# A gated scan layer and a quantised FFN: the FFN in pairs of tiles, its second layer as seven block products

## The chip, the cores and the metric

The kernel runs on all 8 NeuronCores of one Trainium2 chip. Each core has 4 of the 32 batch rows (8192 rows of 1024 features, f32) and runs the same program without talking to the others. The metric is the device time of the slowest core in microseconds.

## What is computed

Both sub-layers have a residual and layernorms around them; `LN` has no weights.

```python
# layer 1: x1 = x + LN(attn(LN(x)))
u  = x @ W_in.T + b_in                 # 1024 -> 1024
h_t = exp(lambda_log) * h_{t-1} + gamma * u_t     # scan over 2048 steps
out = h @ W_out.T + b_out + x          # x here is LN(x)
# layer 2: y = x1 + LN(ffn(LN(x1)))
def quant_act(x):                      # per row
    scale = 127.0 / clip(max(abs(x)), EPS)
    return clip(round(x * scale), -128, 127) / scale
def quant_weight(w):                   # whole matrix: ternary
    s = clip(mean(abs(w)), EPS); return clip(round(w / s), -1, 1) * s
h = gelu(quant_act(x) @ quant_weight(w1).T)       # 1024 -> 4096
ffn = quant_act(h) @ quant_weight(w2).T           # 4096 -> 1024
```

After quantisation both FFN matmuls are products of small integers (activations within 127, weights -1, 0, 1) with scale factors outside.

## The kernel before

**Stage A** (64 tiles of 128 rows, in 16 blocks of 512 rows): layernorm, the `W_in` matmul, the scan on VectorE, the `W_out` matmul. Its result goes to a scratch tensor `aoscr` in HBM. Beside it the weights of the FFN are turned to ternary fp8 (`w1q`, `w2q`, VectorE, L621 and L624), the last of them near the end of the stage.

**Stage B**, the FFN, takes one tile of 128 rows at a time; every engine has its order written out by hand, by slots `s`. In slot `s` TensorE runs `ffn1(s)` (L542: 4 chunks of 1024 hidden columns, 16 matmuls of 512 columns each, into `psh[q % 3]`) and `ffn2(s-2)` (L562: 64 matmuls into `psf`).
- GpSimd loads x and `aoscr` (L380, L381) and works out the one-column statistics: `stats2`, `stats3`, `statsf` (L351 to L369, five steps).
- VectorE runs `residual` (adds `bo`, L687, adds the layernormed x, L690, statistics L692 to L697), `r2_of` (L705 to L712), `scale3` (maximum L717, scale factors), `quant3` (L734, takes the rounding constant off), `max_h` (L741, one for each chunk), `scale4` (L747 to L757), `quant4` (L765, two halves), `stats_f` (L773, L774, L778) and `out` (L782, adds the residual).
- ScalarE runs `ln1_again` (L939), `ln2` (L945), `centre` (L953), `round3` (L960, to f16 with a constant that rounds), `gelu` (L968), `round4` (L976) and `ln4` (L984).
- SP transposes the quantised rows by DMA (`qdT`, L449; `qhT`, L457, two halves).

Statements in one engine's list run strictly in order, so a wait holds all that is behind it.

Of the kernel before, what the change touches and what calls it, by code (L numbers as in the profile page):

```python
# [6 lines left out]
F32 = mybir.dt.float32  # L7
# [13 lines left out]
def build_program(NB=4, L=2048, D=1024, H=4096):  # L21
# [49 lines left out]
    with es:  # L71
# [28 lines left out]

        bn2 = sb("bn2", [128, 24], F32)
        mv2 = sb("mv2", [128, 4], F32)
        ve2 = sb("ve2", [128, 2], F32)
        rstd2 = sb("rstd2", [128, 2], F32)
        nb2 = sb("nb2", [128, 2], F32)
        bn3 = sb("bn3", [128, 24], F32)
        mv3 = sb("mv3", [128, 4], F32)
# [979 lines left out]
```

## Time and profile before

| | us |
|---|---|
| three runs | 2478.06, 2478.35, 2553.6 |
| median | 2478.35 |
| span of the profiled execution, slowest core (core 1) | 2453.2 |
| spans of the 8 cores | 2417.3 to 2453.2 |
| TensorE busy in that span | 2344.0 (96%) |
| VectorE busy | 1542.0 (63%) |
| ScalarE busy | 1331.2 (54%) |
| GpSimd busy | 590.1 (24%) |

The span runs from the first to the last instruction; a run's time holds some 25 us more around it. A matmul's duration in a trace is its latency (380 ns); matmuls overlap, so the distance of their starts says what each costs. "Granted clock" is the TensorE clock that the chip allowed, 1.00 being 2.4 GHz. In the lines of the trace, PE is TensorE, PEld its weight load, DVE VectorE, ACT ScalarE, POOL GpSimd and SP SyncE; L542 is line 542 of the kernel.

### The profile page before, as it was taken

Reading aid. Unit: us, or ns where it says so; the run is one execution under the profiler, and the core shown is the slowest. Engines: PE = TensorE matmul, PEld = TensorE weight load, DVE = VectorE, ACT = ScalarE, POOL = GpSimd, SP = SyncE. Lnnn points to the kernel's source line nnn. Section 1 sums busy time; section 2 is a strip of 40 time slices with the busy share of each in tenths; the row PEclk is TensorE's granted clock in tenths of the full one; section 3 lists DMA queues with packets and bytes.
Section 4 is the critical chain, followed back from the end, with each engine's and each line's share of the span. In section 5 each row is a group of like instructions: output and inputs, shape, how many; then the busy total and the mean of one; then the engine's idle time right before and its main releaser. Section 6 shows DMA issues by size and latency. Waiting matters only on the chain.

```text
span 2453.2 us, 34434 instructions; the slowest of 8 cores (2417.3 to 2453.2 us)
## 1 busy us (share of the span) xinstructions
PE 2344.0 (96%) x10756; PEld 1270.9 (52%) x10756; DVE 1542.0 (63%) x2325; ACT 1331.2 (54%) x1223; POOL 590.1 (24%) x1157
## 2 busy tenths in 40 slices
PE   5998999988799999999999999999999999999997
PEld 4787777767544444444444444444444444444443
DVE  4244776677676666666666666666666666666652
ACT  4776767545465545554555545554555545555541
POOL 2122443333212222222222222222222222222211
PEclk8789999999899999999999999999999999999998
DMA  8866678556364346534443344444554444434431
GB/s 262 253 206 226 218 265 276 188 191 206 122 139 97 99 116 106 106 95 112 112 108 95 96 118 106 108 95 112 107 113 95 96 116 107 108 95 111 92 72 43
DMA packets 401397, 330.54 MB, mean 135 GB/s; under 512 B 341440, under 2 KB 341568, under 8 KB 401216
## 3 DMA queue, kind: packets, MB, share of 16 engines
q1 hardware_dynamic: 354560, 159.42, 30.1%
q0 software_dynamic: 36288, 132.14, 16.2%
q10 hardware_dynamic: 10368, 36.78, 3.9%
q8 instruction: 88, 1.44, 0.2%
q14 instruction: 93, 0.76, 0.1%
HBM read 177.29 MB, written 67.11 MB: 100 GB/s over the span
## 4 chain that ended last, share of the span: by engine, by line
PE 82%; DMA 7%; DVE 4%; issue 3%; ACT 3%; POOL 1%; ACTq 0%; DVEq 0%; POOLq 0%; SPq 0%
PE psh L542 35%; PE psf L562 35%; PE psu L514 7%; PE psa L495 3%; DMA xr<-x 3%; DMA wst<-w2T 3%; DMA wi_stg<-winT 1%; PE psh L562 1%; PE pst L482 1%; ACT gu L864 1%; ACT stg L870 1%; DVE yT L600 1%; DVE bn L586 1%; DVE w2q L621 0%; DVE w2q L624 0%
## 5 line engine op out<-in xcount | busy, mean ns | idle before, releaser
L542 PE MATMUL psh<-w1q,qdT 128*128 128x512 fp8e4 x4096 | 897.9, 380 | 11.0 <-ACT hb L968 5.6
L562 PE MATMUL psf<-w2q,qhT 128*128 128x512 fp8e4 x3968 | 866.5, 379 | 0.0
L968 ACT ACTIVATE hb<-psh,zerov,g 128x1024 f32<-128x1024 f32 x256 | 308.0, 1205 | 648.7 <-PE psh L542 648.7
L542 PEld LDWEIGHTS psh<-w1q,qdT 128*128 128x128 bf16 x4096 | 401.5, 98 | 497.3 <-issue 17.3
L562 PEld LDWEIGHTS psf<-w2q,qhT 128*128 128x128 bf16 x3968 | 387.9, 98 | 468.5
L741 DVE TENSOR_REDUCE mxh<-hb 128x1 f32<-128x1024 f32 x256 | 310.3, 1213 | 124.5 <-ACT hb L968 124.4
L514 PE MATMUL psu<-lnT,winTr 128*128 128x512 f32 x1024 | 258.5, 414 | 34.9 <-ACT gu L864 30.8
L976 ACT ACTIVATE y<-hb,magic,a 128x2048 f16<-128x2048 f32 x128 | 261.1, 2087 | 45.2 <-DVE a L753 43.1
L495 PE MATMUL psa<-woutTr,yT 128*128 128x512 f32 x1024 | 263.5, 413 | 0.0
L514 PEld LDWEIGHTS psu<-lnT,winTr 128*128 128x128 f32 x1024 | 206.3, 203 | 84.2 <-issue 40.3
L773 DVE BATCH_NORM_STATS2 bnf<-psf 128x6 f32<-128x512 f32 x62 | 43.4, 699 | 324.9 <-PE psf L562 324.8
L495 PEld LDWEIGHTS psa<-woutTr,yT 128*128 128x128 f32 x1024 | 199.6, 200 | 39.6
L600 DVE TENSOR_TENSOR_SCAN yT<-lamx,yT,gu 128x512 fp32r<-128x512 f32 x96 | 120.2, 1277 | 83.6 <-ACT gu L864 82.6
L864 ACT ACTIVATE gu<-psu,gbv,vecst 128x512 f32<-128x512 f32 x128 | 99.4, 777 | 129.8 <-PE psu L514 82.3
L765 DVE TENSOR_SCALAR qh<-y 128x2048 bf16<-128x2048 f16 x128 | 88.9, 695 | 49.1 <-ACT y L976 49.1
L953 ACT ACTIVATE cb<-r,nm 128x1024 f32<-128x1024 f32 x64 | 73.4, 1148 | 84.5 <-POOL nm L343 84.5
L482 PE MATMUL pst<-identt,xr 128*128 128x128 f32 x512 | 74.8, 294 | 45.8 <-DMA identt<-ident 18.6
L334 POOL TENSOR_SCALAR ve<-mv 128x1 f32<-128x1 f32 x64 | 36.6, 572 | 326.2 <-DVE mv L712 326.2
L877 ACT ACTIVATE ao<-psa,zerov 128x1024 f32<-128x1024 f32 x64 | 71.3, 1115 | 70.2 <-PE psa L495 70.2
L316 POOL TENSOR_SCALAR ve<-mv 128x1 f32<-128x1 f32 x64 | 16.3, 254 | 382.6 <-DVE mv L697 382.6
L351 POOL TENSOR_TENSOR gsq<-g 128x1 f32<-128x1 f32 x64 | 12.3, 193 | 398.0 <-DVE mvf L778 398.0
L280 POOL TENSOR_SCALAR ve<-mv 128x1 f32<-128x1 f32 x64 | 47.6, 744 | 249.0 <-DVE mv L592 248.5
(80 smaller groups left out, 2203.1 us busy)
## 6 DMA issues: line engine op xcount, KB each, us to landing
stg<-w1T SPq DMA_DIRECT2D x64, 512.0 KB, 8.4
aoscr<-ao ACTq DMA_DIRECT2D x64, 512.0 KB, 7.5
xb<-x POOLq DMA_DIRECT2D x64, 512.0 KB, 4.0
ab<-aoscr POOLq DMA_DIRECT2D x64, 512.0 KB, 4.6
y<-t POOLq DMA_DIRECT2D x64, 512.0 KB, 4.4
xr<-x POOLq DMA_DIRECT2D x60, 512.0 KB, 11.0
stg<-w2T SPq DMA_DIRECT2D x32, 512.0 KB, 8.5
wst<-w2T SPq DMA_DIRECT2D x32, 512.0 KB, 6.6
```

The source lines that it names most:

```text
L482: mm = t.transpose(pst[hf][:, 128 * r:128 * (r + 1)], xr[ta % 4][:, 128 * k:128 * (k + 1)], ident[:])
L495: mm = t.matmul(psa[ta % 2][:, 512 * hf:512 * (hf + 1)], yT3[:, k, 128 * tt:128 * (tt + 1)], woutT3[:, k, 512 * hf:512 * (hf + 1)], start= ...
L514: mm = t.matmul(psu[c % 2][:], winT4[:, k, j, :], lnT3[:, j, :], start=(j == 0), stop=(j == DT - 1))
L542: mm = t.matmul(psh[q % 3][:, 512 * hf:512 * (hf + 1)], qdT3[ta % 2][:, j, :], w1q3[:, j, 1024 * c + 512 * hf:1024 * c + 512 * (hf + 1)], ...
L562: mm = t.matmul(pf[:, 512 * hf:512 * (hf + 1)], qhT3[ta % 2][:, i, :], w2q3[:, i, 512 * hf:512 * (hf + 1)], start=(i == 0), stop=(i == HT ...
L600: v.tensor_tensor_scan(yT3[:, k, :], lamx[:, k:k + 1].to_broadcast([128, TA]), gu[c % 2][:], init, op0=ALU.mult, op1=ALU.add).then_inc(s_y)
L741: v.tensor_reduce(mxh[:, c:c + 1], hb[:, 1024 * c:1024 * (c + 1)], axis=AX.X, op=ALU.max, apply_absolute_value=True).then_inc(s_mh)
L765: v.tensor_scalar(qh[:, sl], y16[:, sl], -MAGIC, None, op0=ALU.add).then_inc(s_qh)
L864: a.activation(gu[c % 2][:], psu[c % 2][:], AF.Identity, bias=gbv[:, k:k + 1], scale=vecs[:, DT + k:DT + k + 1]).then_inc(s_gu)
L953: a.activation(cb[:], r2[t % 6][:], AF.Identity, bias=nm3[:, i:i + 1], scale=1.0).then_inc(s_c)
L968: a.activation(hb[:, 1024 * c:1024 * (c + 1)], psh[q % 3][:], AF.Gelu, bias=zerov[:], scale=g3[:, t % 4:t % 4 + 1]).then_inc(s_gel)
L976: a.activation(y16[:, sl], hb[:, sl], AF.Identity, bias=magic[:], scale=a4[:, t % 2:t % 2 + 1]).then_inc(s_y16)
```

## The change

- The FFN works on pairs of tiles (32 pairs). The pair's quantised hidden rows are four blocks: `a11`, `a12` (first tile, hidden columns 0 to 2047 and 2048 to 4095), `a21`, `a22` (second tile). `w2` is four blocks of 2048 x 512. Instead of eight block products there are seven, of sums of blocks (Winograd's form of Strassen's scheme). All values are integers that f16, fp8 and f32 hold exactly. The first pair is still done with eight (`w2_plain`).
- The sums of activation blocks (`sum_s1` to `sum_s4`, f16) run on VectorE for each pair; the sums of weight blocks (`build_t1` to `build_t4`, fp8) run once, in slots 0 to 2. Partial results are shared in PSUM: `copy1` and `copy5` on ScalarE, `p3_add` and `c22_add` on VectorE.
- `b_out` is added by GpSimd (`add_bo`). The passes `ln1_again` and `ln2` of ScalarE are gone: VectorE does both with a fused multiply-add; what is left of the offset goes into the last layernorm (`nofs`), which gives `statsf` two more steps.
- `psh` has two tiles where it had three, `t4` one where it had two, `q16` takes the place of `q16` and two `qd`; `hb` has two, and the rounded halves are written over it. Eight tiles `R` hold x, the residual and the output.

```diff
-            def residual(t):
-                v.tensor_tensor(ab[i][:], ab[i][:], bo[:], op=ALU.add).then_inc(s_ab)
-                v.wait_ge(s_l1b, t + 1)
-                v.tensor_tensor(ab[i][:], ab[i][:], lb[i][:], op=ALU.add).then_inc(s_at)
+            def resid(t):
+                v.wait_ge(s_ab, t + 1)
+                v.wait_ge(r_ld[j], 16 * (t // 8 + 1))
+                v.scalar_tensor_tensor(ab[i][:], R[j][:], rstd1[:, t:t + 1], ab[i][:],
+                                       op0=ALU.mult, op1=ALU.add).then_inc(s_at)
...
+            def round3(t):
+                a.wait_ge(s_a3, t // 2 + 1)
                 if t >= 1:
+                    a.wait_ge(qdT_ld[(t - 1) % 2], 16 * ((t - 1) // 2 + 1))
...
+            def ln4(t):
+                a.wait_ge(s_rsf, t // 2 + 1)
                 if t >= 1:
+                    a.wait_ge(s_out, t)
+                a.activation(t4[:], (psA if t % 2 == 0 else psB)[:], AF.Identity,
+                             bias=B4[:, j:j + 1], scale=A4[:, j:j + 1]).then_inc(s_t4)
...
# TensorE
-                    if q >= 3:
-                        t.wait_ge(s_gel, q - 2)
+                    if q >= 2:
+                        t.wait_ge(s_gel, q - 1)
...
+            def w2(p):
+                t.wait_ge(a11_ld, 16 * (p + 1))
+                t.wait_ge(s_t4, 2 * p - 1)
+                product(P1, a11_3, b11, True).then_inc(s_w2)
+                t.wait_ge(s_ssum, 4 * (p - 1) + 2)
...
+                t.wait_ge(s_t4, 2 * p)
+                product(P5, a21_3, tw1_3, True).then_inc(s_w2)
...
+                product(P2, s2_3, tw2_3, False).then_inc(s_w2)
...
+                product(P1, a12_3, b21, False).then_inc(s_w2)
...
+                t.wait_ge(s_p3, p)
+                product(P2, s3_3, b12, False).then_inc(s_w2)
+                t.wait_ge(s_ssum, 4 * p)
+                product(P3, s4_3, b22, False).then_inc(s_w2)
+                t.wait_ge(s_c22, p)
+                product(P2, a22_3, tw4_3, False).then_inc(s_w2)
...
# VectorE, slot s
+                a, na, oa = 2 * s, 2 * (s + 1), 2 * (s - 2)
+                run, prep, done = s < NP, s + 1 < NP, s >= 2
+                late = 2 <= s <= NP
+                if done:
+                    stats_f(oa + 1)
+                if prep:
+                    resid(na)
+                if run:
+                    max_h(a, 0)
+                if prep:
+                    resid(na + 1)
+                if run:
+                    max_h(a, 1)
+                if late:
+                    sum_s3(s - 1)
+                    sum_s1(s - 1)
+                if done:
+                    out(oa)
...
+                    quant4(a, 1)
+                if s == 0:
+                    build_t1()
+                if s == 1:
+                    build_t2()
+                    build_t4()
+                if s == 2:
+                    build_t3()
+                if late:
+                    p3_add(s - 1)
+                if prep:
+                    quant3(na)
+                    quant3(na + 1)
+                if run:
+                    quant4(a + 1, 0)
+                    quant4(a + 1, 1)
+                if late:
+                    c22_add(s - 1)
+                if 1 <= s <= NP:
+                    stats_f(2 * (s - 1))
...
# ScalarE, slot s
+                if run:
+                    gelu(x, 0)
...
+                if done:
+                    ln4(ox)
+                if run:
+                    gelu(x, 1)
+                if done:
+                    ln4(ox + 1)
+                if run:
+                    gelu(x, 2)
+                    gelu(x, 3)
...
+                    round4(x, 1)
+                if late:
+                    copy1(s - 1)
+                    copy5(s - 1)
+                if prep:
+                    round3(nx)
+                if run:
+                    round4(x + 1, 0)
+                if prep:
+                    round3(nx + 1)
+                if run:
+                    round4(x + 1, 1)
```

Here `ox` is `oa`, and `nx` is `na`: the pair two slots back and the next one.

## Rows read from the trace of the kernel before

**Rows 1.** The page: its head and busy time of each engine.
```profile
span 2453.2 us, 34434 instructions; the slowest of 8 cores (2417.3 to 2453.2 us)
PE 2344.0 (96%) x10756; PEld 1270.9 (52%) x10756; DVE 1542.0 (63%) x2325; ACT 1331.2 (54%) x1223; POOL 590.1 (24%) x1157
```

**Rows 2.** Stretch: its us, busy PE, PEld, DVE, ACT, POOL (count); granted clock, DMA.
```profile
1200.00:1600.00 400.00, 400.00 (x1855) 181.28 (x1853) 264.53 (x424) 213.25 (x161) 87.82 (x201) 1.00 0.42 104
```

**Rows 3.** The page's groups: shapes and count | busy us, mean ns | idle before, releaser.
```profile
L542 PE MATMUL psh<-w1q,qdT 128*128 128x512 fp8e4 x4096 | 897.9, 380 | 11.0 <-ACT hb L968 5.6
L562 PE MATMUL psf<-w2q,qhT 128*128 128x512 fp8e4 x3968 | 866.5, 379 | 0.0
...
L542 PEld LDWEIGHTS psh<-w1q,qdT 128*128 128x128 bf16 x4096 | 401.5, 98 | 497.3 <-issue 17.3
```

**Rows 4.** Order of time, TensorE: start us, duration us, what, [idle before].
```profile
1206.13 13.98 PE L562 MATMUL psf<-w2q,qhT 128*128 128x512 fp8e4 x64
1219.94 13.98 PE L542 MATMUL psh<-w1q,qdT 128*128 128x512 fp8e4 x64
```

**Rows 5.** Order of time after that block's start at 1219.94, other engines.
```profile
1220.21 0.70 DVE L773 BATCH_NORM_STATS2 bnf<-psf 128x6 f32<-128x512 f32 x1 [5.33 <-PE psf L562]
...
1221.81 1.19 DVE L717 TENSOR_REDUCE mx<-cb 128x1 f32<-128x1024 f32 x1
1222.04 0.19 POOL L351 TENSOR_TENSOR gsq<-g 128x1 f32<-128x1 f32 x1 [5.73 <-DVE mvf L778]
...
1223.71 1.20 ACT L968 ACTIVATE hb<-psh,zerov,g 128x1024 f32<-128x1024 f32 x1 [7.19 <-PE psh L542]
...
1223.96 0.27 POOL L369 TENSOR_SCALAR B<-mvf,A 128x1 f32<-128x1 f32 x1 [0.18 <-POOL A L365]
1224.82 1.20 ACT L984 ACTIVATE t<-psf,B,A 128x1024 f32<-128x1024 f32 x1
1225.09 1.22 DVE L741 TENSOR_REDUCE mxh<-hb 128x1 f32<-128x1024 f32 x1 [1.05 <-ACT hb L968]
...
1226.22 1.22 DVE L782 TENSOR_TENSOR t<-t,r 128x1024 f32<-128x1024 f32 x1
```

**Rows 6.** Order of time: second add of `residual`, and what follows its statistics.
```profile
1230.94 1.23 DVE L690 TENSOR_TENSOR ab<-ab,lb 128x1024 f32<-128x1024 f32 x1 [0.17 <-DVE ab L687]
...
1233.85 1.19 DVE L741 TENSOR_REDUCE mxh<-hb 128x1 f32<-128x1024 f32 x1
```

**Rows 7.** A fused operation in order of time; two of the page's groups.
```profile
613.20 1.28 DVE L624 SCALAR_TENSOR_TENSOR w2q<-wst,nthr,w2q 128x1024 fp8e4<-128x1024 f32 x1
...
L976 ACT ACTIVATE y<-hb,magic,a 128x2048 f16<-128x2048 f32 x128 | 261.1, 2087 | 45.2 <-DVE a L753 43.1
...
L765 DVE TENSOR_SCALAR qh<-y 128x2048 bf16<-128x2048 f16 x128 | 88.9, 695 | 49.1 <-ACT y L976 49.1
```

**Rows 8.** One tile's quantisation and transpose, and transposes' landing (tile `qdT`, 1200 to 1400 us).
```profile
1227.35 0.42 DVE L734 TENSOR_SCALAR qd<-q 128x1024 bf16<-128x1024 f16 x1
...
1227.90 1.22 SPq L449 DMA_TRANSPOSE qdT<-qd  x1
...
DMA to landing us min/median/max: 5.0/5.0/5.0
```

**Rows 9.** Order of time: TensorE's first FFN blocks.
```profile
652.61 7.08 PE L542 MATMUL psh<-w1q,qdT 128*128 128x512 fp8e4 x32
...
662.47 5.30 PE L542 MATMUL psh<-w1q,qdT 128*128 128x512 fp8e4 x16 [2.79 <-ACT ao L877]
...
670.50 18.86 PE L542 MATMUL psh<-w1q,qdT 128*128 128x512 fp8e4 x80 [2.73 <-ACT hb L968]
...
705.40 3.61 PE L542 MATMUL psh<-w1q,qdT 128*128 128x512 fp8e4 x16 [2.89 <-ACT hb L968]
```

**Rows 10.** Order of time: the last tile's statistics and store.
```profile
2435.78 0.70 DVE L773 BATCH_NORM_STATS2 bnf<-psh 128x6 f32<-128x512 f32 x1 [7.14 <-PE psh L562]
...
2443.02 0.64 POOL L385 DMA_DIRECT2D y<-t  x1 [3.24 <-DVE t L782]
```

More of the change, by code:

```diff
@@ new lines, in build_program @@
+        s5 = sb("s5", [128, 512], F32)
+        for i in range(2, 6):
+            R[i] = sb(f"R{i}", [128, D], F32)
+        tw1 = sb("tw1", [128, 8192], FP8)
+        tw2 = sb("tw2", [128, 8192], FP8)
+        tw4 = sb("tw4", [128, 8192], FP8)
+        R[6] = sb("R6", [128, D], F32)
+        R[7] = sb("R7", [128, D], F32)
+        hb = [sb(f"hb{i}", [128, H], F32) for i in range(2)]
+        a11 = sb("a11", [128, 2048], F16)
+        a12 = sb("a12", [128, 2048], F16)
+        a21 = sb("a21", [128, 2048], F16)
@@ L392, in _ @@
[L392 to L393 removed]
             stats3(1)
[L395 to L407 removed]
+            load_ab(2)
@@ new lines, in _ @@
+            load_ab(3)
+            load_x_again(2)
+            load_x_again(3)
+            add_bo(2)
+            add_bo(3)
+            for s in range(NP + 2):
+                na, oa = 2 * (s + 1), 2 * (s - 2)
+                if s >= 2:
+                    statsf(s - 2)
+                if s + 1 < NP:
+                    stats2(na)
+                    stats2(na + 1)
+                if s >= 2:
+                    store_y(oa)
+                if s + 1 < NP:
+                    stats3(na)
+                if s >= 2:
+                    store_y(oa + 1)
+                if s + 1 < NP:
+                    stats3(na + 1)
+                if s + 2 < NP:
+                    load_ab(na + 2)
+                    load_ab(na + 3)
+                    load_x_again(na + 2)
+                    load_x_again(na + 3)
+                    add_bo(na + 2)
+                    add_bo(na + 3)
@@ L410, in _ @@
+            for i in range(8):
+                g.wait_ge(y_st[i], 16 * (NT // 8))
         @blk.sync
@@ new lines, in build_t2, with build_t4, build_t3 @@
+            def build_t2():
+                v.wait_ge(s_tw, 1)
+                for c in range(3):
+                    w2_sum(tw2_3, b22, tw1_3, c)
+                w2_sum(tw2_3, b22, tw1_3, 3).then_inc(s_tw)
+            def build_t4():
+                v.wait_ge(s_tw, 2)
+                for c in range(3):
+                    w2_sum(tw4_3, b21, tw2_3, c)
+                w2_sum(tw4_3, b21, tw2_3, 3).then_inc(s_tw)
+            def build_t3():
+                v.wait_ge(s_w2, 7)
+                for c in range(3):
+                    w2_sum(b12, b22, b12, c)
+                w2_sum(b12, b22, b12, 3).then_inc(s_tw)
```

729 lines of the change are left out of this document (408 added, 321 removed).

## The prediction, made before the changed kernel was run

> **What bounds the kernel now.** I read the page's shares first, then the table of stretches, then the groups, then the order of time. TensorE is busy 96% of 2453.2 us [rows 1]. In the 400 us from 1200 us on it is busy throughout at a granted clock of 1.00, VectorE 264.5 us and ScalarE 213.3 us [rows 2]. Over the whole FFN its matmuls waited 11.0 us in the first layer and 0.0 in the second [rows 3]. So the FFN is bound by the count of matmuls. Blocks of 64 start 13.81 us apart [rows 4]: 0.2158 us a matmul. A chunk or a product (16 matmuls) is 3.45 us, a pair of tiles (256) 55.24 us.
>
> I call "slot s" the stretch in which TensorE runs `w1(2s)`, `w1(2s+1)` and `w2(s-1)`; T is its start, W the start of its `w2`.
>
> **Matmuls.** 31 of 32 pairs take 7 products instead of 8: 31 x 16 x 0.2158 = 107.0 us less. A pair is then 240 x 0.2158 = 51.8 us. The stationary operand becomes f16, as wide as bf16 was; a load takes 98 ns [rows 3] and hides behind a matmul. The steady gain is 3.45 us a pair, and everything hangs on the waits that take its place.
>
> **Load.** VectorE had 36.5 us a pair (264.5/400 x 55.24). It loses two adds of `bo` (2.4 us) and gains four sums (4.9, below) and two adds over PSUM (1.4, by the 0.70 us of L773 [rows 5]); some 40.5 us of 55. ScalarE had 29.5 us, loses four passes and gains two copies. Neither is full; what counts is order.
>
> **First wait, in w1.** The chunks now alternate between two PSUM tiles, so chunk 4 of a slot (due at T+13.81) needs `gelu(x,2)`. ScalarE has `ln4(ox+1)` ahead of that. There is one `t4`, so this waits for `out(oa)`, and on VectorE `out(oa)` stands behind work that starts only when the last product of the slot before is done. In steps, all on VectorE:
> - `stats_f(oa+1)` starts 0.27 after the last matmul and its successor 1.60 later [rows 4, 5]: T+1.87.
> - `resid`: the add with its statistics took 2.91 from L690 to the next instruction [rows 6]. The fused multiply-add is 1.28 where it is to be seen [rows 7] against 1.23: 2.98. T+4.85.
> - `max_h(a,0)` waits for the first gelu, 5.15 after the block's start in the trace (L741 against the matmuls [rows 4, 5]), and gives way after 1.13: T+6.28.
> - `resid(na+1)` 2.98, `max_h(a,1)` 1.13: T+10.39.
> - `sum_s3`, `sum_s1`: 2048 f16 elements, two sources. No row shows it. Below: 0.70, the f16 pass with one source (L765 [rows 7]). Above: 2.4, twice the f32 add of 1024 (L782 [rows 5]). I take 1.22, since its bytes are those of that add. With 1.13 to the next and 0.17 for the wait between them: T+12.82.
> - `out(oa)` 1.22, `ln4(ox+1)` 0.16 later, gelu 1.11 behind that (L968 to L984 [rows 5]) for 1.20, and 0.15 to TensorE: T+16.66.
>
> TensorE stands from T+13.81: **2.8 us** a slot. At 0.70 a sum it is 1.8, at 2.4 it is 5.1.
>
> The Trainium skill ("VectorE: DVE Perf Modes", section "The perf-mode tier table") gives an add of two 16-bit tensors two elements a cycle, 1224 ns for 2048, and one of f32 half that rate; by it the middle value holds.
>
> `statsf` gets two more GpSimd steps (some 0.4 each with its gap; the five took from 1222.04 to 1224.23 [rows 5]), so its result is there at T+5.1; `ln4(ox)` still ends before the gelu due at T+7.2. The late transpose of `a22` (issued at T, landing in about 5 [rows 8]) comes before `sum_s1` wants it. Both cost nothing.
>
> **Queues.** SP still issues six transposes a pair, now in the order a11, two of `q16`, a21, a12, a22. a21 goes at W+19.3 and a12 behind it at about W+21.4, landing near W+26.4, that is T+1.4 of the next slot, where `gelu(x,1)` wants it at T+7.2: hidden. On GpSimd the four loads and two stores of a pair remain; the stores wait for `out` and stand ahead of `stats3`, whose result is wanted by `centre` later. `load_x_again` waits for the store of the tile eight back, done in this slot by T+25, before it is reached. All hidden behind the chunks; a load that came 20 us later would still land before its `resid`.
>
> **Second wait, in w2.** `p3_add` starts 0.27 after product 3: W+10.63. Behind it are `quant3(na)` (done W+11.67), the transpose (0.13 to SP, 5.0 to landing [rows 8]: W+16.8), `round3(na+1)`, which now waits for that landing because `q16` is one buffer (1.23: W+18.1), `round4(x+1,1)` (2.09, L976 [rows 7]: W+20.2) and, on VectorE, `quant3(na+1)`, both `quant4(a+1)` and only then `c22_add`: W+20.9 to 21.6. Product 7 is due at W+20.7: **1.0 us** a slot, none if the chain is a microsecond shorter. VectorE comes to `p3_add` in time: after T+12.8 it has two `r2_of` (3.0 each), six `max_h`, two `max3`, two sums and an `out` (11 x 1.13), two `scale4` (1.1 each), `scale3` (1.5) and two `quant4` (0.6 each), which makes T+36.1, with short waits for gelu and centre T+37; W is T+30.4, so W+10.6 is T+41.
>
> **`b_out` on GpSimd.** No row shows a wide GpSimd add: below, the 1.22 of VectorE; above I take 4.9, four times that, since GpSimd's one-column rows (L351, 0.19 [rows 5]) are no slower than VectorE's. The two adds lie near T+32 to T+37, when TensorE has its chunks. If they shut VectorE out for 4 us in all, that uses the slack ahead of `p3_add`; beyond that each microsecond is one of the slot.
>
> The Trainium skill ("GPSIMD Engine Reference", section 3.1) has GpSimd at 4497 ns for a 2048-element f32 add, near half VectorE's speed, and advises against it; by that the adds take 2.2 each and the slack holds.
>
> **Start.** Two tiles, not one, must be normalised before `w1(0)`: a second `r2_of` (2.9), a second maximum (1.1) and the two scales together make the first quantisation 4.7 later, and `w1(0)` starts at 657.3 instead of 652.6 [rows 9]. It need no longer wait for the last `ao`; with 27.6 for two tiles and 2 for the low clock that this stretch shows, `w1(1)` ends at 687, where the trace has 689.4 [rows 9]. Then pair 1 is late. `gelu(1,3)` ends at 688.5; on VectorE `max_h`, `scale4` and `quant4(0,1)` reach 693.4. `build_t1` follows: four passes of 2048 fp8. Below, 1.22 each; above and taken, 2.3 (twice L782 less its fixed part), 9.2 in all, to 702.6; then `quant3(2)` and the transpose. `w1(2)` starts at **708.3**, 21 us of empty TensorE. In slot 1 the second `q16` transpose and a21 stand ahead of a12 on SP, and `gelu(2,1)` ends 0.7 late; the 18.4 us of `build_t2` and `build_t4` ahead of `quant3(4)` cost 3.3. In slot 2 VectorE begins 5.6 late for its first chain, and `build_t3` makes `p3_add` 5.1 late: 10.7. Two of these gaps are long enough for the clock to fall; after one that did, 16 matmuls took 5.30 instead of 3.61 [rows 9]: 3.4.
>
> **End.** In slot 31 only the first wait is left, shorter without `resid`: 2.1. In slot 32 nothing covers the statistics: product 1 waits for `ln4(60)` until T+6.5. The last product to the end of the span was 17.7 us (2435.5 to 2453.2 [rows 1, 10]); two more GpSimd steps (0.8) and the second `ln4` and `out` behind the first (2.6) make it 21.0.
>
> **Sum**, against the profiled execution: 708.3 + (7696-128) x 0.2158 = 1633.2, + 4.0 + 10.7 + 3.4 + 29 slots x 3.8 = 110.2, + 2.1 + 6.5 + 21.0 = 2499.4. That is 46.2 above 2453.2. The median of the runs, 2478.35, lies 25.2 above that span; I carry that over: **2525 us**, 1.9% more.
>
> **Rivals.**
> 1. *The waits grow* (0.25). Sums at one element a cycle: 29 x 2.3 = 67 more, 2592. Or the clock falls at each first wait: gaps of 2.8 and 2.9 us left it once at 5.30 us and once at 3.61 us for 16 matmuls [rows 9], and my gap is 2.7. That is 29 x 1.7 = 49 more, 2574. For it: the gap is on the edge. Against: the isolated gap kept the full clock.
> 2. *The waits are not there* (0.06). If ScalarE's `ln4(ox+1)` could go at T+10, both waits vanish: 2525-110 = 2415, faster by 2.5%. It decides if the VectorE chain of the head is 2.8 us shorter than its rows. Only the two sums are unmeasured in it, and at their lowest they give back 1.0.
> 3. *Half-way* (0.19). Sums near 0.70 or the second wait absent: 2496, both: 2467.
> 4. *GpSimd holds VectorE* (0.07). Adds of 4.9 that shut it out for 9.8, 4 of it slack: 29 x 5.8 = 168 more, 2693.
>
> The forecast itself (2500 to 2560) has 0.43. The range goes from 2467 (case 3) to 2600 (case 1). The likeliest case's own range straddles 2%, about what this kernel's measurement can tell (2528), so faster 0.05, same 0.47, slower 0.48.
>
> **What would show it.** TensorE should show about 29 gaps of 2.7 us (in the trace, before chunk 4), released by the gelu, and a smaller one ahead of the seventh product, released by VectorE's `c22_add`. VectorE should be gapless from `stats_f` to `out` but for the first gelu. `sum` rows at 1.22, fp8 passes near 2.3, an empty stretch of 21 us before 708. If the pair period is under 53 us the head of the slot is not the chain I read; if it is above 57, look at the sums' mean, at GpSimd's adds and at the granted clock.

## The result, and the profile after

The changed kernel took 2514.14 us in the median of four runs (2505.31 to 2527.67), 1.0129 times the kernel before (interval 1.0087 to 1.0171). It was predicted at 2525 us. So 107 us fewer matmuls made the kernel 1.3% slower. In some executions of any kernel the cores of one die show a lower granted clock and the time is longer; the ratios are of the other executions alone.

The page of the kernel after: its head, busy times, and four of its groups (count | busy us, mean ns | idle before and its releaser).

```profile
span 2503.8 us, 33624 instructions; the slowest of 8 cores (2475.3 to 2503.8 us)
PE 2268.7 (91%) x10260; PEld 1229.0 (49%) x10260; DVE 1744.3 (70%) x2367; ACT 1207.7 (48%) x1157; POOL 793.3 (32%) x1158
...
L639 PE MATMUL psh<-w1q,qdT 128*128 128x512 fp8e4 x4096 | 916.2, 385 | 110.1 <-ACT hb L1196 83.7
L648 PE MATMUL psA<-w2q,a 128*128 128x512 fp8e4 x1056 | 240.1, 381 | 8.4 <-ACT t L1223 8.4
...
L648 PE MATMUL psB<-tw,a 128*128 128x512 fp8e4 x992 | 224.2, 379 | 0.0
...
L433 POOL TENSOR_TENSOR ab<-ab,bo 128x1024 f32<-128x1024 f32 x64 | 151.3, 2383 | 68.2 <-DMA ab<-aoscr 54.6
```

Against [rows 1, 3]: TensorE is 75 us less busy, not 107; more of its work ran at a lower clock (mean 0.959 on this core, 0.973 on that of before). The first layer's matmuls waited 110.1 us where it was 11.0, and 83.7 of that ended with a gelu (L1196). The second layer's waited 13.0 us in all (8.4, and 4.6 ahead of a product in slot 2).

The balance follows from the traces, each figure being the mean of the eight cores. By "the FFN" I mean the time from the start of `w1(0)` to the end of the last product: 1782.9 us before, 1805.7 after. The matmuls take 107.0 less. Against that stand 80.4 of waits ahead of chunk 4 in slots 3 to 30, 9.7 of low clock behind them, 42.0 of waits and low clock in slots 0 to 2 and 12.6 in the last two slots, where the FFN before had 15.1 in all. A steady slot (55.02) is about as long as a pair was (55.24). The gain of the seven products is eaten by the waits, and the loss is made at the two ends: in the first slots, in the handover from stage A (52.0 for 39.4) and behind the last product (22.9 for 17.7). Stage A up to its last block was 16.0 us longer than in the trace of before as well; whether the change did that is open (see "The 25.2 us carried over" below).

The same stretch as [rows 2] (us, busy PE, PEld, DVE, ACT, POOL, granted clock, DMA), kernel after, core 2:

```profile
1200.00:1600.00 400.00, 381.80 (x1765) 172.06 (x1764) 304.14 (x435) 189.52 (x150) 142.31 (x206) 1.00 0.45 109
```

TensorE now stands still 18.2 us in 400, 2.5 a slot. VectorE has 304.1/400 x 54.57 = 41.5 us a slot (40.5 reckoned), so it is not full either.

TensorE of one steady slot in order of time, kernel after (start us, duration us, what, idle before). Slot start, the chunk after the wait, products 6 and 7, and the next slot:

```profile
1231.94 13.98 PE L639 MATMUL psh<-w1q,qdT 128*128 128x512 fp8e4 x64
1248.52 13.97 PE L639 MATMUL psh<-w1q,qdT 128*128 128x512 fp8e4 x64 [2.60 <-ACT hb L1196]
...
1279.60 3.62 PE L648 MATMUL psA<-w2q,s 128*128 128x512 fp8e4 x16
1283.05 3.62 PE L648 MATMUL psB<-tw,a 128*128 128x512 fp8e4 x16
1286.51 13.98 PE L639 MATMUL psh<-w1q,qdT 128*128 128x512 fp8e4 x64
```

The slot lasts 1286.51 - 1231.94 = 54.57 us: 240 x 0.2158 = 51.79 and one wait of 2.78 (the profile shows 2.60 of it as idle). Products 6 and 7 start 3.45 apart: no wait ahead of the seventh. Before, a pair took 55.24 [rows 4].

What the chunk waits for, same slot, VectorE and ScalarE:

```profile
1232.28 0.70 DVE L942 BATCH_NORM_STATS2 bnf<-psB 128x6 f32<-128x512 f32 x1 [1.85 <-PE psB L648]
...
1233.92 1.28 DVE L818 SCALAR_TENSOR_TENSOR ab<-R,rstd,ab 128x1024 f32<-128x1024 f32 x1
...
1237.09 1.22 DVE L874 TENSOR_REDUCE mxh<-hb 128x1 f32<-128x1024 f32 x1
...
1238.22 1.28 DVE L818 SCALAR_TENSOR_TENSOR ab<-R,rstd,ab 128x1024 f32<-128x1024 f32 x1
...
1241.19 1.20 DVE L874 TENSOR_REDUCE mxh<-hb 128x1 f32<-128x1024 f32 x1
...
1242.30 1.22 DVE L906 TENSOR_TENSOR s<-a 128x2048 f16<-128x2048 f16 x1
1243.62 1.23 DVE L911 TENSOR_TENSOR a<-a 128x2048 f16<-128x2048 f16 x1
1244.76 1.22 DVE L951 TENSOR_TENSOR R<-t,R 128x1024 f32<-128x1024 f32 x1
...
1246.08 1.20 ACT L1223 ACTIVATE t<-psB,B,A 128x1024 f32<-128x1024 f32 x1 [5.28 <-DVE R L951]
...
1247.18 2.29 ACT L1196 ACTIVATE hb<-psh,zerov,g 128x1024 f32<-128x1024 f32 x2
```

VectorE goes from the statistics to `out` (L951) with no hole over 0.2 us. `ln4(ox+1)` (L1223) stood 5.28 us at the head of ScalarE's list for that `out`. The gelu that frees the PSUM tile was behind it, though its own chunk was in PSUM by T+10.5.

Not every slot is 54.57. On core 2 the block of 64 after the wait ran at a reduced clock in 9 of the 29 slots 3 to 31, on the other cores in 2 to 9. One such, core 2, in order of time:

```profile
1028.81 15.45 PE L639 MATMUL psh<-w1q,qdT 128*128 128x512 fp8e4 x64 [2.60 <-ACT hb L1196]
```

The stretches of that block and of what follows, with the granted clock as the last figure but two:

```profile
1029.00:1044.00 15.00, 15.00 (x64) 6.54 (x63) 13.36 (x18) 8.46 (x7) 8.19 (x14) 0.91 0.30 107
1044.00:1080.00 36.00, 36.00 (x169) 16.31 (x167) 24.08 (x38) 14.20 (x11) 10.02 (x14) 1.00 0.53 106
```

The granted clock was 0.91 over that block: part of it at 1.2 GHz, the rest at 2.4, and full afterwards. The block took 15.45 us instead of 13.97. From 1029 to 1032 the granted clock was 0.53, from 1032 on 1.00.

The beginning of the FFN after:

```profile
630.50 4.72 POOL L433 TENSOR_TENSOR ab<-ab,bo 128x1024 f32<-128x1024 f32 x2 [13.54 <-DMA bo<-b_out]
...
633.03 3.27 DVE L818 SCALAR_TENSOR_TENSOR ab<-R,rstd,ab 128x1024 f32<-128x1024 f32 x1 [3.54 <-POOL ab L433]
...
648.78 1.15 ACT L1179 ACTIVATE R<-R,nm 128x1024 f32<-128x1024 f32 x1 [7.50 <-POOL nm L360]
649.84 0.76 ACT L1105 ACTIVATE gu<-psu,gbv,vecst 128x512 f32<-128x512 f32 x1
...
652.55 13.20 PE L594 MATMUL psa<-woutTr,yT 128*128 128x512 f32 x50 [3.04 <-DVE yT L733]
...
669.86 29.47 PE L639 MATMUL psh<-w1q,qdT 128*128 128x512 fp8e4 x128 [4.11 <-DMA qdT<-q]
...
707.17 8.89 DVE L954 TENSOR_TENSOR tw<-w2q 128x2048 fp8e4<-128x2048 fp8e4 x4
...
719.83 30.14 PE L639 MATMUL psh<-w1q,qdT 128*128 128x512 fp8e4 x128 [20.50 <-DMA qdT<-q]
```

### The profile page after: what moved, and what is told of

The parts are those of the page before. It is cut to its first block, busy times and chain, and to the rows that moved or that the text cites. A ratio compares the mean times of both kernels' runs of the same rounds, so it can differ in the third digit from the quotient of the medians.

```text
span 2503.8 us, 33624 instructions; the slowest of 8 cores (2475.3 to 2503.8 us)
## 1 busy us (share of the span) xinstructions
PE 2268.7 (91%) x10260; PEld 1229.0 (49%) x10260; DVE 1744.3 (70%) x2367; ACT 1207.7 (48%) x1157; POOL 793.3 (32%) x1158
## 4 chain that ended last, share of the span: by engine, by line
PE 59%; DVE 16%; issue 10%; DMA 8%; ACT 4%; POOL 2%; DVEq 1%; ACTq 0%; POOLq 0%; SPq 0%
PE psh L639 20%; PE psB L648 17%; PE psA L648 13%; PE psu L613 6%; DMA xr<-x 3%; PE psa L594 3%; DVE ab L818 3%; DMA wst<-w2T 2%; ACT hb L1196 2%; DVE R L951 2%; DVE bn L821 1%; DVE s L906 1%; DVE bn L822 1%; DMA wi_stg<-winT 1%; DVE tw L954 1%
## 5 line engine op out<-in xcount | busy, mean ns | idle before, releaser
L639 PE MATMUL psh<-w1q,qdT 128*128 128x512 fp8e4 x4096 | 916.2, 385 | 110.1 <-ACT hb L1196 83.7
L639 PEld LDWEIGHTS psh<-w1q,qdT 128*128 128x128 f16 x4096 | 403.7, 99 | 617.8 <-issue 155.7
L1196 ACT ACTIVATE hb<-psh,zerov,g 128x1024 f32<-128x1024 f32 x256 | 304.6, 1203 | 484.6 <-PE psh L639 480.8
L874 DVE TENSOR_REDUCE mxh<-hb 128x1 f32<-128x1024 f32 x256 | 309.5, 1209 | 23.3 <-ACT hb L1196 20.5
L1203 ACT ACTIVATE hb<-hb,magic,a 128x2048 f16<-128x2048 f32 x128 | 266.6, 2083 | 5.2 <-DVE a L894 4.9
L648 PE MATMUL psA<-w2q,a 128*128 128x512 fp8e4 x1056 | 240.1, 381 | 8.4 <-ACT t L1223 8.4
L648 PE MATMUL psB<-tw,a 128*128 128x512 fp8e4 x992 | 224.2, 379 | 0.0
L433 POOL TENSOR_TENSOR ab<-ab,bo 128x1024 f32<-128x1024 f32 x64 | 151.3, 2383 | 68.2 <-DMA ab<-aoscr 54.6
L648 PEld LDWEIGHTS psA<-w2q,a 128*128 128x128 f16 x1056 | 103.6, 98 | 134.6 <-issue 11.3
L1186 ACT ACTIVATE q<-R,magic,a 128x1024 f16<-128x1024 f32 x64 | 79.4, 1241 | 165.4 <-DMA qdT<-q 163.9
L648 PEld LDWEIGHTS psB<-tw,a 128*128 128x128 f16 x992 | 97.1, 98 | 117.0 <-issue 0.2
L899 DVE TENSOR_SCALAR hb<-hb 128x2048 f16<-128x2048 f16 x128 | 108.8, 850 | 30.0 <-ACT hb L1203 29.7
L648 PE MATMUL psB<-w2q,s 128*128 128x512 fp8e4 x496 | 113.7, 383 | 4.6 <-DVE psA L928 4.6
```

Source lines behind the costliest of these rows:

```text
L433: g.tensor_tensor(ab[i][:], ab[i][:], bo[:], op=ALU.add).then_inc(s_ab)
L639: mm = t.matmul(psh[q % 2][:, 512 * hf:512 * (hf + 1)], qdT3[ta % 2][:, j, :], w1q3[:, j, 1024 * c + 512 * hf:1024 * c + 512 * (hf + 1)], ...
L648: mm = t.matmul(bank, act[:, k, :], wt[:, k, :], start=(first and k == 0), stop=(k == KH - 1), skip_group_check=True)
L874: v.tensor_reduce(mxh[:, m + c:m + c + 1], hb[t % 2][:, 1024 * c:1024 * (c + 1)], axis=AX.X, op=ALU.max, apply_absolute_value=True).then_i ...
L899: v.tensor_scalar(y16(t, hf), y16(t, hf), -MAGIC, None, op0=ALU.add).then_inc(s_qh)
L1186: a.activation(q16[:], R[t % 8][:], AF.Identity, bias=magic[:], scale=a3[:, t % 4:t % 4 + 1]).then_inc(s_q16)
```

## The experiments

The question was where the gain of the seven products went. The theory: it goes into the wait ahead of chunk 4, set by the head chain (VectorE's work from the statistics to `out`, then `ln4(ox+1)`, then the gelu), because `ln4(ox+1)` is ahead of a gelu. Rival (a): VectorE, with 5 us more work a slot, is the bound. Rival (b): the products themselves have become dearer. Every experiment is an edit of the changed kernel.

**e1: take the wait away on VectorE.** `out(oa)` goes ahead of the sums.

```diff
                     resid(na + 1)
+                if done:
+                    out(oa)
                 if run:
                     max_h(a, 1)
                 if late:
                     sum_s3(s - 1)
                     sum_s1(s - 1)
-                if done:
-                    out(oa)
```

> One edit: on VectorE `out(oa)` stands ahead of `max_h(a,1)` instead of behind the two sums. If the first wait is that chain alone, `out(oa)` ends at T+10.4, `ln4(ox+1)` at T+11.7, `gelu(x,2)` at T+12.9, ahead of the T+13.81 at which chunk 4 wants it: the 2.60 us gap of each slot is gone, the slot is 51.8 us, and with 29 x 2.8 = 81 and the clock falls behind those gaps (about 14) the kernel comes to about 2420. If the cause is that VectorE is too full for a 51.8 us slot, the wait only moves (ahead of `round4`, of product 5 or of product 7) and the slot stays at 53.5 or more: above 2480.

The profiled run took 2445.56 us (median of four 2451.93); the kernel before ran at 2476.35 on that chip. The wait ahead of chunk 4 is gone on every core. What is left stands ahead of the seventh product: 0.3 to 1.7 us in 14 of 29 slots of core 2, 0.4 to 1.9 in 7 of core 7. One of them, core 2, in order of time:

```profile
1068.82 4.66 POOL L433 TENSOR_TENSOR ab<-ab,bo 128x1024 f32<-128x1024 f32 x2 [1.72 <-DMA ab<-aoscr]
1068.92 2.26 DVE L857 TENSOR_SCALAR g<-cl,sw 128x2 f32<-128x2 f32 x1
...
1071.17 1.21 DVE L874 TENSOR_REDUCE mxh<-hb 128x1 f32<-128x1024 f32 x1
...
1072.30 1.73 DVE L899 TENSOR_SCALAR hb<-hb 128x2048 f16<-128x2048 f16 x1
...
1087.32 3.61 PE L648 MATMUL psB<-tw,a 128*128 128x512 fp8e4 x16 [1.71 <-DVE psB L932]
```

And a stretch of 400 us of the same core:

```profile
1600.00:2000.00 400.00, 399.08 (x1847) 180.20 (x1846) 314.47 (x455) 195.24 (x153) 149.04 (x214) 1.00 0.45 110
```

An operation on two columns (L857) lasts 2.26 us and starts 0.1 us after a GpSimd add; without one beside it, it takes 0.23. Then `quant4` (L899) lasts 1.73, not 0.69. `max_h` (L874), between them and beside the adds too, keeps its 1.21. VectorE's busy share rose from 76% to 79% of a stretch while TensorE had its full rate, which speaks against (a). The whole took 2446 and not some 2420 because of these waits and because the slowest cores lost time in stage A and in the first two slots: core 7 took 2444.0 us and had a granted clock of 0.84 from 200 to 600 us and of 0.75 from 690 to 800, core 2 took 2401.2 us and had 0.95 and 0.91 in the like stretches. The FFN took 1729.7 us, 76 less than in the changed kernel.

**e2: take it away on ScalarE.** VectorE's order stays, `gelu(x, 2)` goes ahead of `ln4(ox + 1)`.

```diff
+                if run:
+                    gelu(x, 2)
                 if done:
                     ln4(ox + 1)
                 if run:
-                    gelu(x, 2)
                     gelu(x, 3)
```

> One edit on ScalarE alone: `gelu(x,2)` ahead of `ln4(ox+1)`, VectorE's order as it was. By the chain theory the gap ahead of chunk 4 goes, as in the run with `out` early, since `gelu(x,2)` then starts at T+10.7; `ln4(ox+1)` follows at T+14.1 and the slot is 51.8 us, about 2420 in all. If the matter is VectorE's own lateness and not what ScalarE holds behind `ln4`, the gap stays at 2.6.

It took 2443.52 us. ScalarE in one slot of core 1:

```profile
1262.58 1.20 ACT L1196 ACTIVATE hb<-psh,zerov,g 128x1024 f32<-128x1024 f32 x1 [1.77 <-PE psh L639]
...
1266.08 1.20 ACT L1223 ACTIVATE t<-psB,B,A 128x1024 f32<-128x1024 f32 x1 [2.30 <-DVE R L951]
```

The stretch of [rows 2] in that kernel:

```profile
1200.00:1600.00 400.00, 398.16 (x1844) 179.70 (x1842) 324.36 (x458) 198.51 (x157) 149.25 (x224) 1.00 0.45 111
```

The gelu now waits only for its matmuls, and `ln4` comes after it. With all passes of VectorE in place and only two ScalarE operations exchanged, the wait is gone. That is the clearest evidence for the head chain: neither VectorE's load nor the cost of a product changed. The FFN took 1737.3 us, 68 less. The total misses the expected 2420 for the reason seen in e1: ahead of product 7 this core waited 0.3 to 2.4 us in 17 of 29 slots.

**e3: lengthen the head by one pass** (1.13 us to the next instruction) ahead of `sum_s3`.

```diff
                 if late:
+                    v.tensor_reduce(dmy[:], hb[0][:, 1024:2048], axis=AX.X, op=ALU.max)
                     sum_s3(s - 1)
```

> One VectorE pass of 1.13 us more (a maximum that nobody reads) just ahead of `sum_s3` in slots 2 to 32. By the chain theory every gap ahead of chunk 4 grows by 1.13 to 3.7, and since gaps of 2.6 already let the clock fall in about 9 of 29 slots, at 3.7 nearly all do (1.6 each): 33 + 30 = some 60 us more, about 2575. If VectorE has room in the head of the slot, nothing changes.

Measured 2587.94 us. Core 3, one slot in order of time:

```profile
1440.05 15.66 PE L640 MATMUL psh<-w1q,qdT 128*128 128x512 fp8e4 x64 [3.73 <-ACT hb L1198]
```

2.60 + 1.13 = 3.73: the pass is paid in full, so nothing in the head had room. The slot is 57.37; 1.7 of that is the clock, which now fell behind all but five of this core's gaps in slots 3 to 30. In the mean of the eight cores these 28 slots took 57.31 instead of 55.02, 64 us in all: 31 for the pass and 33 for the clock, which cost 42 where it had cost 10. The FFN took 69 us more, the whole kernel 74.

**e4: keep everything but the seven products**: eight plain products in each slot; sums, `build`s, `p3_add`, `c22_add` and the copies gone.

```diff
-                product(P5, a21_3, tw1_3, True).then_inc(s_w2)
-                product(P2, s2_3, tw2_3, False).then_inc(s_w2)
...
+                product(P2, a21_3, b11, True)
+                product(P5, a21_3, b12, True).then_inc(s_w2)
+                product(P1, a12_3, b21, False).then_inc(s_w2)
+                product(P3, a12_3, b22, False).then_inc(s_w2)
...
-                if late:
-                    sum_s3(s - 1)
-                    sum_s1(s - 1)
```

> The second layer of every pair as eight plain products, with no sums, copies or PSUM adds and no built weights; all else as in the changed kernel. Matmuls: 55.24 us a pair. The head of VectorE's slot is shorter by the two sums (2.4), so a wait of 0.3 is left: a slot of 55.6 against 54.57 (and 0.5 of slow clock in that one), 29 x 0.5 = 15 more; without `build_t1` to `build_t3` the start gives back 8.9 + 2 + 4. About 2514, the same as the changed kernel: the seven products then bring nothing as they stand. If the sums and adds cost more than the head chain (VectorE and PSUM contention), this is clearly faster than the changed kernel, below 2490.

Measured 2516.01 us, 1.0187 of its before (1.0119 to 1.0255), not to be told from the changed kernel's 1.0129. The FFN took 1804.5 us (1803.9 to 1805.7 over the cores), where the changed kernel's took 1805.7. Core 2, a chunk after the wait in order of time:

```profile
1300.02 13.97 PE L638 MATMUL psh<-w1q,qdT 128*128 128x512 fp8e4 x64 [0.41 <-ACT hb L1153]
```

The stretch of that core:

```profile
1200.00:1600.00 400.00, 398.61 (x1844) 179.67 (x1842) 259.30 (x383) 176.76 (x131) 124.64 (x199) 1.00 0.43 107
```

Without the two sums (2.5 us) in the head the idle time falls from 2.60 to at most 0.5 in all but three of this core's steady slots (1.1 to 1.2 in those), and a slot is 55.5 to 55.9 us. In the mean of the cores a slot takes 55.67, so of the 3.45 that a product saves the changed kernel keeps 0.65 (18 us in 28 slots); the wait and the clock behind it eat the rest. It also keeps 3 in the last two slots and loses 23 in slots 0 to 2 (176.7 us against 154.0). Together they cancel. Rival (b) falls too: products start 3.45 apart in both.

**e6: `b_out` back on VectorE**, inside `resid`.

```diff
+                v.tensor_tensor(ab[i][:], ab[i][:], bo[:], op=ALU.add).then_inc(s_ab)
+                v.wait_ge(s_ab, t + 1)
                 v.scalar_tensor_tensor(ab[i][:], R[j][:], rstd1[:, t:t + 1], ab[i][:],
```

> The changed kernel with `b_out` added on VectorE again, ahead of the fused multiply-add of `resid`: 1.22 + 0.17 more for each tile. Both `resid` of a slot stand in the head chain, so the gap ahead of chunk 4 grows by 2.8 to 5.4, and the clock falls behind nearly every one (1.6 each, against 9 of 29 before): 29 x 2.8 + 20 x 1.6 = 113 more, near 2625. If that add is free on VectorE (63% busy before), the gap stays at 2.6.

It took 2611.87 us. Core 2:

```profile
1153.78 16.44 PE L636 MATMUL psh<-w1q,qdT 128*128 128x512 fp8e4 x62 [5.11 <-ACT hb L1197]
```

Two adds more in the head made the gap 2.5 longer, and the clock fell behind each, on every core. Moving `b_out` to GpSimd was worth about 98 us in this order (112 in the FFN).

**e5: `out` early and no `b_out` at all.** The output lacks `b_out`, so this time is that of a kernel with 64 GpSimd adds less.

```diff
-                g.tensor_tensor(ab[i][:], ab[i][:], bo[:], op=ALU.add).then_inc(s_ab)
...
-                v.wait_ge(s_ab, t + 1)
+                v.wait_ge(ab_ld[i], 16 * (t // 2 + 1))
```

> `out` early, as before, and `b_out` left out altogether (no add on any engine). In the run with `out` early a wait of 0.3 to 1.9 us ahead of product 7 remained in 15 of 29 slots. If GpSimd's adds cause it, by holding VectorE's small passes just ahead of `p3_add` (one of 0.23 us took 2.26, one of 0.69 took 1.73), it is gone in nearly all slots, and the first `resid` starts 2.4 earlier and takes 1.3 instead of 3.3, so that `w1(0)` begins about 4 us earlier. If the transpose's landing (3.0 to 4.8 us) causes it, the wait stays in as many slots.

It took 2398.18 us. Core 1's stretch:

```profile
1200.00:1600.00 400.00, 400.00 (x1855) 181.38 (x1854) 297.28 (x454) 194.75 (x153) 113.64 (x199) 1.00 0.48 115
```

Core 0's first `resid` in order of time:

```profile
627.98 1.26 DVE L815 SCALAR_TENSOR_TENSOR ab<-R,rstd,ab 128x1024 f32<-128x1024 f32 x1
```

No steady slot of any core has a wait ahead of the seventh product, VectorE is 17 us less busy in 400 than in e1's stretch, and the first `resid` takes 1.26 us, not 3.27. The FFN took 1704.7 us, 25 less than in e1. So the GpSimd adds were what made the passes long in e1.

**e9: lengthen the second chain** by one pass between `p3_add` and `quant3(na)`.

```diff
                     p3_add(s - 1)
+                    v.tensor_reduce(dmy[:], R[2 * s % 8][:], axis=AX.X, op=ALU.max)
```

> The changed kernel with one VectorE pass of 1.13 us more (a maximum that nobody reads) between `p3_add` and `quant3(na)`. In the changed kernel `c22_add` ended at 1282.33 and product 7, due at 1283.05, did not wait: 0.58 us of room with the 0.14 of the signal. By the chain quant3, transpose, round3, quant3, quant4, c22_add (with the transpose at 3.1, not 5.0), the pass takes that room and leaves a wait of 0.5 to 0.6 ahead of product 7 in most slots, beside the unchanged 2.60 ahead of chunk 4: 29 x 0.55 = 16 more. If the chain hangs on something else (the copies, product 5), no wait appears there.

Measured 2523.52 us. Core 1, products 6 and 7:

```profile
1563.64 3.62 PE L649 MATMUL psA<-w2q,s 128*128 128x512 fp8e4 x16
1567.38 3.61 PE L649 MATMUL psB<-tw,a 128*128 128x512 fp8e4 x16
```

They are 3.74 apart, not 3.45. A pass of 1.13 us came out on this core as 0.2 to 0.6 in 22 of 28 slots and as 1.5 to 1.8 in six, in the mean of the cores as 0.54 a slot. The FFN took 23 us more: 15 of these waits and 8 of clock. The chain that the prediction drew there exists, and had about 0.8 us of room in most slots.

**e7: the two edges.** `centre(0)` goes behind the last `gamma_u` of stage A; the `build`s go behind `quant4(a + 1, 1)`.

```diff
-            for k in range(2, 7):
+            for k in range(2, 8):
                 gamma_u(NBLK - 1, k)
             centre(0)
-            gamma_u(NBLK - 1, 7)
...
                     quant4(a + 1, 1)
+                if s == 0:
+                    build_t1()
+                if s == 1:
+                    build_t2()
+                    build_t4()
                 if late:
                     c22_add(s - 1)
```

> The changed kernel with the two ends of stage A mended and nothing in the steady slots: on ScalarE `centre(0)` behind the last `gamma_u`, and on VectorE `build_t1`, `build_t2` and `build_t4` behind the last `quant4` of their slots. If `centre(0)` (which ScalarE entered 7.5 us before its operand was there) holds the last scan, the last layer-1 matmuls end 2.5 us earlier. If the weight sums hold the first transposes, the empty stretch ahead of `w1(2)` shrinks by 8.9, from 20.5 to 11.6, and the 1.8 ahead of `w1(4)` goes; slot 2 keeps its waits, since VectorE enters it as late as before. About 13 less in all.

It took 2495.2 us. Core 3:

```profile
713.13 22.44 PE L639 MATMUL psh<-w1q,qdT 128*128 128x512 fp8e4 x96 [11.69 <-DMA qdT<-q]
...
740.01 8.75 PE L639 MATMUL psh<-w1q,qdT 128*128 128x512 fp8e4 x32 [4.43 <-ACT hb L1196]
...
794.67 5.36 PE L639 MATMUL psh<-w1q,qdT 128*128 128x512 fp8e4 x16 [7.93 <-ACT hb L1196]
```

The gap ahead of `w1(2)` fell from 20.5 to 11.7, but 4.4 came back inside slot 1 and some 5 in slot 2: the builds are VectorE work that somebody waits for wherever they stand. From `w1(0)` to slot 3 it took 175.1 us instead of 176.1, and the FFN took 1805.2, as in the changed kernel: of the 13 us expected, the 10.7 of the slots did not come. The handover part was as reckoned (47.4 to 51.2 us from the last block's first matmul to `w1(0)`, 50.9 to 54.3 in the changed kernel; means 49.1 and 52.0). The rest of the lower total lies ahead of that block, where this edit changes nothing.

**e10: the mended version.** `out` early, and `add_bo` waits until `quant3(na)` is done.

```diff
                     load_x_again(na + 3)
+                    g.wait_ge(s_qd, na + 1)
                     add_bo(na + 2)
```

> `out` early, and GpSimd's adds held until `quant3(na)` is done; the ends of stage A as in the changed kernel. If the wait of 0.3 to 1.9 ahead of product 7, left in 15 of 29 slots with `out` early alone, comes from GpSimd's adds holding VectorE, it is gone here: slots of 51.8, 8 to 15 less than with `out` early alone, 2430 to 2440. If it comes from the transpose's landing, it stays in half the slots and the time stays near 2450.

2407.27 us, 0.9761 of the kernel before (0.9728 to 0.9793). Core 5, in order of time:

```profile
1290.24 0.23 DVE L858 TENSOR_SCALAR g<-cl,sw 128x2 f32<-128x2 f32 x1
...
1298.06 4.65 POOL L433 TENSOR_TENSOR ab<-ab,bo 128x1024 f32<-128x1024 f32 x2 [9.63 <-DVE q L868]
```

Its stretch:

```profile
1200.00:1600.00 400.00, 400.00 (x1855) 181.35 (x1854) 304.24 (x455) 196.90 (x155) 152.05 (x222) 1.00 0.46 110
```

GpSimd does as much as before, but now under VectorE's wait for `round3`. The two-column pass is back at 0.23, and TensorE is busy 400 of 400: a slot is 51.80. Only cores 3 and 4 still have a wait ahead of product 7, in 2 and 4 slots. The FFN took 1704.7 us, as without any adds (e5). The total is lower than the 2430 to 2440 expected. Against e1 the FFN took 25 us less, 14 of them in slots 3 to 30, where 8 to 15 were expected. Two things were not expected: the way to slot 3 is shorter too (168.0 against 178.5 us), and stage A ran better here than on the slowest cores of e1.

**e8** is e10 with both edits of e7.

> All together: `out` early, both ends mended, and GpSimd's adds held until `quant3(na)` is done, which puts them where VectorE waits for the transpose. Slots of 51.8 with a wait ahead of product 7 in a few only; against the run with `out` early alone (2452): 13 for the ends and about 12 for that wait, near 2427, about 2% under the kernel before. If GpSimd's adds are as much in the way there (they now end at W+16.4, where `quant3(na+1)` wants to start), the wait ahead of product 7 becomes longer and the gain is only the 13.

2407.71 us, 0.9734 (0.968 to 0.9789). That is 19 us below what was expected, as in e10, and the total cannot be told from e10's. In the trace the handover is 5.3 us shorter (48.5 against 53.8) and slots 0 to 2 are 2.1 longer.

**e11: e4 with the same repair**: eight products, `out` early, `add_bo` late, `centre(0)` behind `gamma_u`.

> The best version (2407.7 us) with eight plain products instead of seven, no sums, copies, PSUM adds or built weights. With the waits gone on both sides the seven products are worth their matmuls: 31 x 3.45 = 107 in the slots, less about 15 that the built weights cost in slots 0 to 2: 2408 + 92 = 2500. If the seven products are hidden work as dear as what they save, this is within 1% of the best version.

2485.89 us, 1.0087 (1.0059 to 1.0116), TensorE busy 400 of 400; 2500 was expected. On the same chip 1.0087/0.9761 = 1.033, some 79 us. That is what seven products bring once nothing waits: 107 us of matmuls less some 28. The traces of e10 and e11 say where most of the 28 are. The FFN differs by 86.5 us (1704.7 and 1791.2). Slots 0 to 2, where the weight sums are built, take 168.0 us with seven products and 152.4 with eight; they should be 3.45 shorter, so 19 are lost there. Another 4.5 are the handover, since e11 has `centre(0)` in its better place and e10 has not. The last 4 or so were not traced. The other 0.9%, e11 against the kernel before, is the price of pairs: its FFN is 8.3 us longer (1791.2 against 1782.9) and its handover 9.9 (49.3 against 39.4).

**All of them, from the traces.** The FFN (`w1(0)` to the end of the last product) in us, mean of eight cores and range. Stage A is not in it, and it differs between cores and between executions by more than most of these edits bring.

| kernel | FFN | range |
|---|---|---|
| before | 1782.9 | 1781.5 to 1784.0 |
| changed | 1805.7 | 1797.5 to 1811.0 |
| e1, `out` early | 1729.7 | 1726.1 to 1732.8 |
| e2, gelu ahead of `ln4` | 1737.3 | 1730.8 to 1749.3 |
| e3, one pass more in the head | 1874.9 | 1868.2 to 1883.2 |
| e4, eight products | 1804.5 | 1803.9 to 1805.7 |
| e5, `out` early, no `b_out` | 1704.7 | 1704.0 to 1705.5 |
| e6, `b_out` on VectorE | 1917.9 | 1915.3 to 1921.4 |
| e7, the edges | 1805.2 | 1797.1 to 1810.2 |
| e8, e10 and the edges | 1705.9 | 1705.0 to 1707.7 |
| e9, one pass more in the second chain | 1829.0 | 1826.0 to 1832.8 |
| e10, `out` early, `add_bo` late | 1704.7 | 1702.5 to 1708.2 |
| e11, the same with eight products | 1791.2 | 1790.3 to 1792.3 |

## Why the prediction was right, and where it was not

- **Matmuls.** As reckoned: 0.2158 us each, 3.45 a product.
- **First wait.** As reckoned: 2.8 us a slot, 2.78 in 21 of 28 slots of core 2 and 2.9 in the mean; the chunk started at T+16.58 against T+16.66. The sums took 1.22 and 1.23, the middle of their bounds. The trace agrees with the Trainium skill here ("VectorE: DVE Perf Modes", "The perf-mode tier table"), which has 1224 ns for an add of two 16-bit tensors of this size. e2 and e3 show that the chain sets it, and e1 with e4 what it costs.
- **Second wait.** Wrong: 1.0 was predicted, none was there on six cores, and one on each of the two others. The mis-sized term is the transpose's landing, 5.0 us by [rows 8]. In the kernel after it was 3.1. Tile `qdT`, 1200 to 1400 us, same view as [rows 8]:

```profile
DMA to landing us min/median/max: 3.0/3.1/3.3
```

  With it `c22_add` ended at 1282.33, some 0.7 ahead of product 7. In the same kernel with a longer chain (e9) the wait appears. It was worth 29 us of the sum. Why the transpose landed faster was not traced.
- **The clock.** The sum had it fall twice, and rival 1 at every first wait (49 us). On core 2 it fell at 9 of 29, which cost 15 us; in the mean of the cores it cost 10. Neither case was drawn: for the steady slots the sum put this term at nothing. On core 2 four of 21 gaps of 2.60 were followed by a low clock, and five of seven between 2.8 and 3.7. The prediction had said that an isolated gap like its own kept the full clock. Rows 9 hold three such gaps, and it weighed two. Behind the third, of 2.73, 80 matmuls took 18.86 us where 17.4 is full speed, and the granted clock was 0.57 from 670 to 674 us.
- **Steady slots together.** Slots 3 to 30 ran from 845.94 to 2392.51 us, 55.23 each. Predicted was 51.79 + 3.8 = 55.6; before it was 55.24. An absent wait and an unforeseen clock loss cancelled in part. On the other cores they were 54.8 to 55.2.
- **`b_out`.** 2.33 us at the least, 2.38 in the mean, inside the bounds 1.22 and 4.9 and close to the 2.2 that the prediction worked out from the Trainium skill ("GPSIMD Engine Reference", section 3.1). Rival 4's mechanism is real: VectorE's short passes are held while GpSimd adds (2.26 instead of 0.23). In the changed kernel that fell into room and cost next to nothing in the steady slots. It cost 25 us once the head wait was mended (e1 against e5). The Trainium skill ("SBUF — State Buffer", section "SBUF: two separate sides") has GpSimd share a port pair with those VectorE operations that run in a 2-port mode or have two inputs in SBUF, and whichever starts first holds it for its whole instruction. The trace agrees: in e1 the held pass ended at 1071.18, one add of 2.33 after 1068.82.
- **Slots 0 to 2.** From `w1(0)` to slot 3, 180 us were reckoned, 176.1 measured. The empty stretch ahead of `w1(2)` was 20.5 against 21, the fp8 passes 2.22 each against 2.3.
- **Start.** Wrong: `w1(0)` was to be 4.7 later, at 657.3; it came at 669.9. Stage A up to its last block was 6.5 longer on that core. The rest is in the handover: from the last block's first matmul to `w1(0)` it took 41.4 us on the core of before and 52.2 on that of after, 10.8 more and not 4.7 (all cores: 38.3 to 41.4 before, 50.9 to 54.3 after, 12.6 more in the mean). The step counted a second `r2_of` and a maximum, but left out three things that the rows above show. The pair of GpSimd adds (4.72) stands ahead of the first `resid`. That `resid` took 3.27 instead of 1.28 beside the second add. And `centre(0)` stood 7.50 us on ScalarE with `gamma_u(7)` behind it, which the last scan block needs. The experiments give the sizes: without the adds the handover is 46.7 (e5), with `centre(0)` later 49.1 (e7). Together these two make 8.2, and the mean of 52.0 exceeds the reckoned 39.4 + 4.7 by 7.9.
- **End.** The last statistics to the end of the span took 22.6 (20.7 reckoned, 17.4 before); slots 31 and 32 took 88.7 (84.9 reckoned), for the wait ahead of `w2(31)` was 8.41, not 6.5, and its first product ran 5.40 us at a low clock:

```profile
2454.95 5.40 PE L648 MATMUL psA<-w2q,a 128*128 128x512 fp8e4 x16 [8.41 <-ACT t L1223]
...
2481.24 0.70 DVE L942 BATCH_NORM_STATS2 bnf<-psB 128x6 f32<-128x512 f32 x1 [1.84 <-PE psB L648]
```

- **The sum.** Against the profiled execution 2499.4 was predicted and 2503.8 measured: +12.6 for the start, -3.9 for slots 0 to 2, -10.0 for the steady slots, +3.8 for the last two, +1.9 for the end. That it came out so near is partly luck of signs, and that the median came out 11 us under 2525 is due to the constant in the next item.
- **The 25.2 us carried over.** Wrong, and so is the sentence ahead of the prediction that a run's time holds some 25 us more around the span. The profiled run of the kernel after took 2505.31 us with a slowest span of 2503.8; in e10 the two are 2405.68 and 2404.1. The surroundings are 1.5 us. The 25 us lie between executions. On the eight cores of the kernel before, the FFN from `w1(0)` to the last statistics is 1781.8 to 1784.3 us while the spans differ by 36, so the spread comes from stage A and the handover; that the other runs of before were long for the same reason was not traced. In all twelve other traced executions stage A's last block began at 603 to 619 us in the mean of the cores, in that of before at 593. The prediction should have been a range of starts, not a constant.

Rival 2 (waits gone at the cost of nothing) was told as what happens if VectorE's head were 2.8 us shorter. e10 shows it as a choice of order: 2407.27 us, near its 2415. The nearness is in part luck: that figure held the 25 us, and span against span it is 2404.1 against 2390.

## What to carry to other kernels

Fewer matmuls pay in full only if what makes their operands, here two 1.2 us sums, stands behind everything that frees PSUM for the next matmul. Read the head of the slot as a chain across engines, and look first for an operation that waits at the head of an in-order list with a ready one behind it: moving `out` three passes forward, with the GpSimd add put under a wait of VectorE, turned +1.3% into -2.4%. Before taking a constant from one profiled execution, compare its span with its own run's time.

## What the runs showed of the hardware that was not expected

- Two gaps of the same length, 2.60 us, behind the same work, left the clock full in one slot and lowered it in another (block of 64 in 13.97 or 15.4 us). Gaps of 3.7 to 4.7 lowered it in 23 of 28 slots of one core (e3), gaps of 5.1 and more in all 28 of every core (e6).
- A transpose of the same size landed in 5.0 us in one kernel and in 3.1 in the other. What makes the difference was not traced; a landing time goes into a sum with both ends.
- A GpSimd add of 2.33 us stretched a two-column VectorE pass ten-fold, while `max_h`, which reads one operand and reduces it, took 1.21 in the same stretch.
- Core 2 took 8.89 us for four fp8 adds of 2048: 2.22 each, while f16 adds of that size took 1.22.
